# Reordering TensorE's work in an attention slot, with a row-tiled subtraction of the maximum

### Which function is being tuned?

```python
# x (8, 512, 512), ctx (8, 120, 512), mask (8, 120); N_HEADS 16, dh 32, INNER 2048
def _layernorm(x, axis=-1, eps=1e-05):
    m = jnp.mean(x, axis=axis, keepdims=True)
    v = jnp.var(x, axis=axis, keepdims=True)
    return (x - m) / jnp.sqrt(v + eps)
...
    q = heads(query @ Wq + bq) / scale
    k = heads(key @ Wk + bk)
    v = heads(value @ Wv + bv)
    scores = jnp.einsum('bhqd,bhkd->bhqk', q, k)
    scores = jnp.where(mask[:, None, None, :] == 0, NEG_INF, scores)
    attn = jax.nn.softmax(scores, axis=-1)
    ctx = jnp.einsum('bhqk,bhkd->bhqd', attn, v)
    ctx = ctx.transpose(0, 2, 1, 3).reshape(B, Qlen, HDIM)
    out = ctx @ Wo + bo
...
def _weight_quant(w):
    scale = 1.0 / jnp.clip(jnp.mean(jnp.abs(w)), 1e-05)
    return jnp.clip(jnp.round(w * scale), -1.0, 1.0) / scale
def _act_quant(x):
    scale = 127.0 / jnp.clip(jnp.max(jnp.abs(x), axis=-1, keepdims=True), 1e-05)
    return jnp.clip(jnp.round(x * scale), -128.0, 127.0) / scale
def _bitlinear(x, w):
    return jnp.einsum('bsi,oi->bso', _act_quant(x), _weight_quant(w))
...
    gate = jax.nn.silu(_bitlinear(x, w_gate))
    up = _bitlinear(x, w_up)
    return _bitlinear(gate * up, w_down)
...
    x = x + attention(_layernorm(x), ctx, ctx, mask, ...)
    x = x + ffn(_layernorm(x), w_gate, w_up, w_down)
```

### What was edited?

- The subtraction of the maxima uses 32 rows of the array per head instead of 128: `part` holds every maximum twice, the transpose so gives 128 rows, in each head's 32 rows 16 of the high and 16 of the low part, and `pick` is one 128x128 tile of signs. The four heads' products stand in four row tiles.
- From slot 5 on TensorE's order is: scores, turned x, three quarters of the output projection (of tile s-5 instead of s-4), turned maxima, its last quarter, values of slot s-1, subtraction, query of slot s+1, turned xq (of tile s-7 instead of s-6), keys and values of slot s+2.
- In slots 0 to 4 the query of slot s+1 stands before the turned maxima, in the bank `OX`, and keys and values go to `PJ`.
- The sums of absolute weights are all on ScalarE, four a slot, spread over the slot. The other engines' lists, the stores and the hand-over to the feed-forward part follow.

```diff
@@ -182,11 +182,12 @@
         x1 = sb("x1", [P, 4, X1W])
         xq = sb("xq", [P, 2, D], BF16)
         z = sb("z", [P, 4, D])
-        part = sb("part", [P, HG * 16])
-        m_neg = sb("m_neg", [P, 32])
+        part = sb("part", [P, HG, 2, 16])
+        m_all = sb("m_all", [P, 32])
+        m_hi = sb("m_hi", [P, 32], F32R)
         mm = sb("mm", [P, 32], F32R)
         spread = sb("spread", [P, 16, 32], F32R)
-        pick = sb("pick", [P, HG, P], F32R)
+        pick = sb("pick", [P, P], F32R)
         ones_row = sb("ones_row", [P, S], F32R)
         mask_rows = sb("mask_rows", [P, B, P], F32R)
...
@@ -318,13 +320,12 @@
 
             def load_abs(n):
                 if n >= 4:
-                    sp.wait_ge(w_abs_act if n % 2 else w_abs_dve, (n - 4) // 2 + 1)
+                    sp.wait_ge(w_abs_out, n - 3)
                 sp.dma_start(w_abs[:, n % 4, :], w_all[n]).then_inc(w_abs_in[n % 4], 16)
 
             def load_raw(n):
                 if n < 2:
-                    sp.wait_ge(w_abs_dve, CHUNKS // 2)
-                    sp.wait_ge(w_abs_act, CHUNKS // 2)
+                    sp.wait_ge(w_abs_out, CHUNKS)
                 else:
                     sp.wait_ge(w_round, n - 1)
                     sp.wait_ge(w_t_out, n - 1)
...
@@ -491,7 +494,6 @@
 
             def spread_max(s):
 
-                pool.wait_ge(m_hi_out, s + 1)
                 pool.wait_ge(m_lo_out, s + 1)
                 if s > 0:
                     pool.wait_ge(max_taken, s * HG)
...
@@ -524,30 +526,32 @@
 
 
             nc.gpsimd.memset(near[:], 0.0).then_inc(setup_pool, 1)
-            nc.gpsimd.memset(head_a[:], -1.0).then_inc(setup_pool, 1)
-            nc.gpsimd.memset(head_b[:], -1.0).then_inc(setup_pool, 1)
+            nc.gpsimd.memset(low_half[:], 1.0).then_inc(setup_pool, 1)
             nc.gpsimd.memset(w_sums[:], 0.0).then_inc(setup_pool, 1)
             nc.gpsimd.memset(k_hi[:, :, SK:P].bitcast(F32), 0.0).then_inc(setup_pool, 1)
             nc.gpsimd.memset(k_lo[:, :, SK:P].bitcast(F32), 0.0).then_inc(setup_pool, 1)
             nc.gpsimd.memset(ones_row[:].bitcast(F32), 1.0).then_inc(setup_pool, 1)
             nc.gpsimd.memset(mask_rows[:, :, SK:P].bitcast(F32), 2 * NEG).then_inc(setup_pool, 1)
-            done = IDENT_DONE + 8
+            done = IDENT_DONE + 7
             for k in range(8):
                 pool.wait_ge(setup_pool, done + k)
                 nc.gpsimd.affine_select(out=near[:], in_=near[:], compare_op=ALU.not_equal, fill=1.0, base=-16 * k,
                                         pattern=[[-1, 16]], channel_multiplier=1).then_inc(setup_pool, 1)
             done += 8
 
-            for half, head in ((0, head_a), (64, head_b)):
-                pool.wait_ge(setup_pool, done)
-                nc.gpsimd.affine_select(out=head[:], in_=head[:], compare_op=ALU.is_ge, fill=0.0, base=-half,
-                                        pattern=[[-16, HG]], channel_multiplier=1).then_inc(setup_pool, 1)
-                pool.wait_ge(setup_pool, done + 1)
-                nc.gpsimd.affine_select(out=head[:], in_=head[:], compare_op=ALU.is_ge, fill=0.0, base=half + 15,
-                                        pattern=[[16, HG]], channel_multiplier=-1).then_inc(setup_pool, 1)
-                done += 2
             pool.wait_ge(setup_pool, done)
-            nc.gpsimd.tensor_tensor(head_a[:], head_a[:], head_b[:], ALU.add).then_inc(setup_pool, 1)
+            nc.gpsimd.affine_select(out=low_half[:], in_=low_half[:], compare_op=ALU.is_ge, fill=0.0, base=-16,
+                                    pattern=[[-DH, HG]], channel_multiplier=1).then_inc(setup_pool, 1)
+            pool.wait_ge(setup_pool, done + 1)
+            nc.gpsimd.affine_select(out=low_half[:], in_=low_half[:], compare_op=ALU.is_ge, fill=0.0, base=31,
+                                    pattern=[[DH, HG]], channel_multiplier=-1).then_inc(setup_pool, 1)
+            pool.wait_ge(setup_pool, done + 2)
+            nc.gpsimd.tensor_tensor(low_half[:, 0:2], low_half[:, 0:2], low_half[:, 2:4], ALU.add).then_inc(setup_pool, 1)
+            pool.wait_ge(setup_pool, done + 3)
+            nc.gpsimd.tensor_tensor(is_low[:], low_half[:, 0:1], low_half[:, 1:2], ALU.add).then_inc(setup_pool, 1)
+            pool.wait_ge(setup_pool, done + 4)
+            nc.gpsimd.tensor_scalar(sign[:], is_low[:], -2.0, 1.0, ALU.mult, ALU.add).then_inc(setup_pool, 1)
+            done += 4
             pool.wait_ge(bias_in, 32)
             nc.gpsimd.tensor_scalar(bq_sb[:], bq_sb[:], DH ** -0.5, 0.0, ALU.mult, ALU.add).then_inc(setup_pool, 1)
             assert done + 2 == POOL_SETUP
...
@@ -646,16 +650,21 @@
                 mm_.then_inc(scores, 1)
 
             def turn_max(s):
-                pe.wait_ge(part_out, s * HG + HG)
-                if s >= 7:
-                    pe.wait_ge(xq_out, s - 6)
-                nc.tensor.transpose(DEN[0:HG * 16, 0:P], part[:], ident[:]).then_inc(max_turned, 1)
+                pe.wait_ge(part_out, (s + 1) * (HG + 1))
+                if s >= 8:
+                    pe.wait_ge(xq_out, s - 7)
+                elif s == 0:
+                    pe.wait_ge(q_lo_out, 1)
+                nc.tensor.transpose(DEN[:, 0:P], part[:].rearrange("p h r j -> p (h r j)"), ident[:])\
+                    .then_inc(max_turned, 1)
 
             def take_max(s):
                 pe.wait_ge(spread_out, s + 1)
                 for hl in range(HG):
-                    nc.tensor.matmul(SC[hl][:], pick[:, hl, :], spread[:].rearrange("p j t -> p (j t)"),
-                                     start=False, stop=True, skip_group_check=True).then_inc(max_taken, 1)
+                    rows = slice(hl * DH, (hl + 1) * DH)
+                    nc.tensor.matmul(SC[hl][:], pick[rows, :], spread[rows].rearrange("p j t -> p (j t)"),
+                                     start=False, stop=True, skip_group_check=True,
+                                     tile_position=(hl * DH, 0)).then_inc(max_taken, 1)
 
             def value_product(s):
                 four = s % 4
...
@@ -669,7 +678,7 @@
                 if s + 1 < NS:
                     pe.wait_ge(m_out, s + 2)
                 else:
-                    pe.wait_ge(xq_out, s - 5)
+                    pe.wait_ge(xq_out, s - 6)
                 for hl in range(HG):
                     mm_ = nc.tensor.matmul(DEN[hl * DH:(hl + 1) * DH, :], ones[0:SK, 0:DH],
                                            probs[0:SK, hl, :], start=True, stop=True, tile_position=(0, hl * DH))
...
@@ -683,15 +692,17 @@
                                               halves[:, 2 * c * P:2 * (c + 1) * P:2], ident16[:])
                 mm_.then_inc(xq_turned, 1)
 
-            def project_o(t, where):
+            def project_o(t, where, chunks=range(G)):
                 b, j = t // TT, t % TT
                 if t == 0:
                     pe.wait_ge(wo_in, 16)
-                pe.wait_ge(att_out, b * G + G)
-                for m in range(G):
+                if 0 in chunks:
+                    pe.wait_ge(att_out, b * G + G)
+                for m in chunks:
                     mm_ = nc.tensor.matmul(where[:], att_t[:, b % 2, m, j * P:(j + 1) * P], wo_sb[:, m, :],
                                            start=(m == 0), stop=(m == G - 1))
-                mm_.then_inc(o_proj, 1)
+                if G - 1 in chunks:
+                    mm_.then_inc(o_proj, 1)
 
             pe.wait_ge(setup_pool, IDENT_DONE)
             for n in range(4):
...
@@ -711,39 +722,43 @@
             def slot(s):
                 head_scores(s)
                 if s == 7:
-                    pe.wait_ge(w_abs_dve, CHUNKS // 2)
-                    pe.wait_ge(w_abs_act, CHUNKS // 2)
+                    pe.wait_ge(w_abs_out, CHUNKS)
                     nc.tensor.matmul(PJ[:, 0:CHUNKS], ones[:], w_sums[:], start=True, stop=True).then_inc(w_sum, 1)
                     pe.wait_ge(w_step, 1)
                 if s + 5 < NS:
                     if s == 0:
                         pe.wait_ge(xn_lo_out, 5)
+                    elif s <= 5:
+                        pe.wait_ge(v_out, s + 2)
                     turn_x(s + 5, PJ)
+                if s < 5:
+                    pe.wait_ge(v_out, s + 1)
+                    project_q(s + 1, OX)
+                if s >= 5:
+                    pe.wait_ge(v_out, min(s + 2, NS))
+                    if s == 31:
+                        pe.wait_ge(x1_out, 27)
+                    project_o(s - 5 if s < 31 else 27, OX, (0, 1, 2))
+                turn_max(s)
+                if s >= 5:
+                    project_o(s - 5 if s < 31 else 27, OX, (3,))
+                if s > 0:
+                    value_product(s - 1)
+                take_max(s)
+                if s + 5 < NS:
+                    pe.wait_ge(xn_lo_out, s + 6)
+                if 5 <= s < NS - 1:
+                    project_q(s + 1, PJ)
+                if s >= 7:
+                    pe.wait_ge(den_step, (s - 1) * 3 + 1)
```

(159 more changed lines are left out.)

1 line of the change is left out of this document (removed).

### Where does the old version spend its time?

The page is one execution under the profiler, slowest core; times in us unless marked ns, Lnnn a source line. Parts: engine busy times, 40 slices in busy tenths (PEclk is TensorE's granted clock), DMA queues, the critical chain, the costliest instruction groups (busy, mean ns, idle before and its releaser), DMA issues.

```text
span 834.7 us, 12917 instructions
## 1 busy us (share of the span) xinstructions
PE 780.3 (93%) x4097; PEld 422.0 (51%) x4130; DVE 577.9 (69%) x1206; ACT 482.9 (58%) x651; POOL 200.9 (24%) x320
## 2 busy tenths in 40 slices
PE   3789998999999999999999788999999999999996
PEld 2655655655555655656554233444444444444442
DVE  6377896877787777877676666666666666666663
ACT  2244453556565656565556357666666666666663
POOL 5432444343444444443132320000000000000000
PEclk9799999999999999999999899999999999999998
DMA  9445523443535253533536614445444444444443
GB/s 323 164 156 198 207 95 101 132 125 134 144 103 174 85 176 100 146 105 116 211 100 240 220 53 99 114 116 117 116 116 115 114 114 114 117 114 115 117 101 89
DMA packets 115958, 112.68 MB, mean 135 GB/s; under 512 B 73039, under 2 KB 82255, under 8 KB 115911
## 3 DMA queue, kind: packets, MB, share of 16 engines
q1 hardware_dynamic: 114144, 108.98, 44.8%
q10 hardware_dynamic: 1767, 3.10, 1.1%
HBM read 68.00 MB, written 27.28 MB: 114 GB/s over the span
## 4 chain that ended last, share of the span: by engine, by line
PE 78%; DVE 11%; DMA 5%; ACT 3%; issue 2%; POOL 1%; SPq 0%; ACTq 0%
PE bank L765 13%; PE bank L777 13%; PE bank L692 13%; PE bank L763 12%; PE bank L626 10%; DVE part L1065 8%; PE bank L667 3%; PE bank L640 3%; DMA w_abs<-in_w_all 3%; PE bank L674 3%; PE bank L657 3%; DMA x_in<-in_x 2%; DVE w_sums L1130 1%; PE bank L652 1%; PE bank L644 1%
## 5 line engine op out<-in xcount | busy, mean ns | idle before, releaser
L765 PE MATMUL bank<-w_tern,xq_b 128*128 128x512 bf16 x512 | 195.8, 382 | 1.2 <-issue 0.2
L763 PE MATMUL bank<-w_tern,xq_b 128*128 128x512 bf16 x492 | 188.2, 383 | 0.0
L1205 DVE TENSOR_TENSOR hid<-bank,gate 128x512 f32<-128x512 f32 x128 | 88.2, 689 | 102.5 <-ACT gate L945 102.5
L945 ACT ACTIVATE gate<-bank,s_gu 128x512 f32<-128x512 f32 x128 | 86.7, 678 | 104.6 <-PE bank L765 104.6
L777 PE MATMUL bank<-w_tern,hid_t 128*128 128x512 bf16 x499 | 130.1, 383 | 5.1 <-DMA hid_t<-hid_q 4.4
L692 PE MATMUL bank<-wo_sb,att_t 128*128 128x512 f32 x256 | 116.6, 599 | 0.0
L1208 DVE TENSOR_REDUCE hmax<-hid 128x1 f32<-128x512 f32 x128 | 87.8, 686 | 4.4
L1065 DVE TRANSPOSE_TENSOR_REDUCE part<-bank 128x16 f32<-128x512 f32 x128 | 80.2, 684 | 13.3 <-PE bank L644 13.3
L777 PEld LDWEIGHTS bank<-w_tern,hid_t 128*128 128x128 bf16 x512 | 50.4, 99 | 66.3 <-DMA hid_t<-hid_q 5.2
L763 PEld LDWEIGHTS bank<-w_tern,xq_b 128*128 128x128 bf16 x512 | 50.5, 99 | 62.9 <-issue 4.3
L765 PEld LDWEIGHTS bank<-w_tern,xq_b 128*128 128x128 bf16 x512 | 50.5, 99 | 61.4 <-issue 2.6
(11 more groups left out here) (104 smaller groups left out, 1196.6 us busy)
## 6 DMA issues: line engine op xcount, KB each, us to landing
w_abs<-in_w_all SPq DMA_DIRECT2D x24, 512.0 KB, 5.4
w_raw<-in_w_all SPq DMA_DIRECT2D x24, 512.0 KB, 5.0
x_d<-x SPq DMA_DIRECT2D x32, 256.5 KB, 3.0
x_b<-x_d SPq DMA_DIRECT2D x32, 256.5 KB, 3.0
x_in<-in_x SPq DMA_DIRECT2D x32, 256.0 KB, 3.7
x_res<-in_x SPq DMA_DIRECT2D x32, 256.0 KB, 4.1
out_y<-y_out SPq DMA_DIRECT2D x32, 256.0 KB, 2.0
w_d<-w_t SPq DMA_DIRECT2D x24, 256.0 KB, 5.2
```

What stands on the lines that cost most here:

```text
L763: nc.tensor.matmul(gates[:], xq_b[:, four, c, :], w_tern[:, unit_place(u), c, :], start=(c == 0), stop=(c == KC - 1))
L765: mm_ = nc.tensor.matmul(ups[:], xq_b[:, four, c, :], w_tern[:, unit_place(FU + u), c, :], start=(c == 0), stop=(c == KC - 1))
L945: nc.scalar.activation(gate[:, u % 2, :], (where or GB[u % 2])[:], ACT.Silu, scale=s_gu[:, four, 0:1])\
L1205: nc.vector.tensor_tensor(hid[:, two, cols], (where or UB[u % 2])[:], gate[:, u % 2, :], ALU.mult)\
```

### How fast was the old version?

| | |
|---|---|
| median of three runs | 835.95 us (832.2 to 837.94) |
| the profiled execution's own time, its span | 836.48 us, 834.7 us |
| mean granted TensorE clock | 0.975 |
| busy: TensorE, VectorE, ScalarE, GpSimd | 780.3, 577.9, 482.9, 200.9 us |
| the chain that ended last: TensorE, VectorE, DMA, ScalarE | 78%, 11%, 5%, 3% |
| TensorE busy in 56.90 to 103.30 us | 43.67 of 46.40 us, clock 0.89 |
| TensorE busy in 306.39 to 454.60 us | 143.92 of 148.21 us, clock 1.00 |
| TensorE busy in 500.00 to 834.70 us | 323.29 of 334.70 us, clock 0.99 |

### What was predicted before the run?

The prediction took TensorE to bound the kernel where the change acts: nearly full from slot 5 on, not full in the first slots. It summed 836 - 20 (slots 5 to 31) - 10 (five early slots) = 806 us, range 797 to 821.

### Faster or slower?

Run time went down by 5.2%.

The changed kernel takes 792.53 us (median of 4 runs, 791.84 to 793.23) against 836.35 us for the kernel before beside it. The ratio is 0.9476, 95% interval 0.9458 to 0.9493: 43.8 us less. The profiled execution has a span of 791.2 us (before: 834.7) and a mean granted clock of 0.985 (before: 0.975).

A forecast was written before the change was run, and what follows sets the result against it.

The forecast's parts named there:

- the two places of the gain: Slots 5 to 31, claimed 27 x 0.75 = 20 us; and the five early slots, claimed about 10 us.
- Steady slots: Slots 5 to 31: each claimed 0.75 us shorter than 13.54 us, 20 us over 27 slots.
- The row tiling: Subtraction of the maxima on TensorE: 1.09 us at full height to 0.40 us row-tiled, claimed 0.69 us a slot.
- The wait of 0.28 us before the turned maxima: TensorE before the turned maxima: 0.28 us wait claimed to go, covered by three quarters of an output projection.
- a tighter chain on VectorE: VectorE from the denominators to the next low part of Q: 0.2 us taken back from the gain.
- Early slots: First five slots: about 11 us each instead of 12.9 without output projection, claimed gain about 10 us.
- 9.9 less 0.97: Early slots: 9.9 us of TensorE for a slot without output projection, minus 0.97 us for tiling and removed wait.
- some waits at the lower clock: Early slots: waits kept on top of TensorE's work, bringing a slot to about 11 us; not sized separately.
- the forecast's reading of the chain: Slots 2 to 4: waits run through a late 6.78 us load of weights; Q would no longer wait for it.
- 0.75 us for slot 31: Slot 31, counted as the last of slots 5 to 31, each claimed 0.75 us shorter.

The follow-up runs named there:

- 814.3: Changed kernel with Q of the first five slots again behind the values, sums of the weights all on ScalarE: 814.28 us, ratio 0.9717.

### Why was the prediction right in direction and too small?

The forecast was 806 us with a range of 797 to 821; the kernel took 792.5 us, below the range. That it would be clearly faster was right, and so were the two places of the gain, but 30 us were forecast and 43.8 came. Of the 14 us that were missed, about 6 lie in the first slots, 4 to 5 in the steady ones and 3 behind them.

**The main cause of the outcome.** TensorE bounded the attention slots, and the change took away both work and waits of it: work by the tiling and by cheaper joins in every slot, waits above all in the first five slots, where Q is now ready before the scores that need it. Between the profiled executions (834.7 to 791.2 us) slots 0 to 5 gave 16.3 us with the moved output projection left out, slots 6 to 30 gave 24.5 us with it counted back, and slot 31 with the feed-forward part 2.8 us. In slots 8 to 29 TensorE's idle time fell from 7.2 us to 0.2 us and its busy time from 290.7 to 275.8 us. In slots 0 to 4 its idle time fell from 7.0 to 3.2 us and its busy time from 60.1 to 43.9 us (3.6 of that is the moved projection).

**Steady slots: 0.75 us each was forecast, 0.99 measured (13.54 to 12.54, mean of slots 8 to 29).** The terms:

- The row tiling was put at 0.69 us: 1.09 us for the four full-height products less 0.40 us for four 32-row products, a duration read from the scores. This was too much. With the tiling undone in the new kernel the slot is 13.05 us, so it is worth 0.51 us. The 0.40 us came from a row with other neighbours. Inside the run of scores a group of four 32-row products costs 0.23 us from its start to the next; the first and the last group of that run, next to full-height work, cost 0.34; the subtraction, a single group between other shapes, costs 0.44, against 0.93 at full height. Going from start to start would not have mended the forecast: 0.93 - 0.23 is 0.70 us, since both durations reach past the next start by about 0.16 us, which drops out of their difference. The Trainium skill, "Perfetto Trace Analysis", section "Tensor Engine Instruction (MATMUL, LD_WEIGHTS)", says that the profiler estimates TensorE's end times and does not observe them; the trace agrees, since the durations reach past the next start: a group that starts at 288.32 us and is given 1.20 us is followed by one that starts at 289.35.
- The wait of 0.28 us before the turned maxima went, as forecast.
- An order worth only that 0.28 us was too little. With the full-height subtraction in both, the new order takes the slot from 13.54 to 13.05 us: 0.49. The other 0.2 us lie in joins between instructions. The transpose of the maxima was followed by the next matmul after 0.23 us and is followed after 0.11 us now, with a quarter of the output projection behind it instead of the values; the output projection itself went from 3.58 to 3.53 us, start to start.
- I took back 0.2 us for a tighter chain on VectorE. It cost nothing: in the steady slots of the new kernel the low part of Q is ready 0.37 us before the scores that read it (297.03 + 0.72 = 297.75, scores at 298.12). TensorE's idle time of 0.2 us in all of slots 8 to 29 leaves no room for it. This was the step with no row behind it.

The too large tiling term and the two too small ones leave about 0.23 us a slot, or 5 us over slots 8 to 29.

**The strongest interaction was not in the sum.** Terms were added as if independent. The tiling alone in the old kernel left the time unchanged (836.8 us, ratio 1.000, 0.9975 to 1.0025) and brought the slot only from 13.54 to 13.38 us: it adds a copy of the maxima on VectorE ahead of a wait that was already there, which grows from 0.33 to 0.55 us, and the tiles stand behind full-height products, which costs another 0.1 us. With an order that covers this wait it is worth 0.51 us a slot and 13.4 us in all. Neither part is worth by itself what it is worth in the pair.

**Early slots: 10 us was forecast, 16.3 measured.** This is the larger miss, 6 us of the 14, and the step that failed is the waits that the forecast left in. It worked out 8.9 us of TensorE's work for a slot (9.9 less 0.97) and put the slot at 11 us because it kept "some waits at the lower clock", 2.1 us. Almost none were left: slots 1 to 3 take 9.32 us, TensorE is busy in 9.16 of them, and the granted clock is 1.00 in all of them, where before it was 0.90 over the five slots, with slots at 0.76 and at 0.85. The clock in these rows fell after the longer waits: before, TensorE sat idle for 1.33 and 1.03 us ahead of the scores of slots 2 and 4 and ran parts of these slots at 1.2 GHz (granted clock 0.76 and 0.89); ahead of slots 1 and 3 it was 0.64 us, and these ran at 2.4 GHz. After, slots 1 to 4 have no such pause and stay at 2.4 GHz. The clock's share was not measured by itself; 10% of 67.1 us is 6.7 us, and that is the most it can have given. The waits cost a lot without it: before, slots 1 and 3 ran at a granted clock of 1.00 and still took 12.8 and 12.5 us, against 9.32 now.

That the early gain came from the order and from the sums was right, and each was needed. With only the first five slots' order undone (all sums on ScalarE, three of the four in a slot ahead of Q) the kernel took 808.4 us; with only the sums undone, half of them back on VectorE at the end of a slot, it took 820.4 us. The second is as large as it is because of the place and not the engine: the same sums on the same engines, but made in the middle of the slot, took 799.9 us. At the end of a slot VectorE's first sum holds up the issue of all four loads behind it, ScalarE waits for its chunk (32.3 us in all against 5.4), and Q, though TensorE has it ready, waits in ScalarE's list behind that chunk. So the forecast's reading of the chain, a late load ahead of Q, named a real cause, but a cause that stood half hidden behind another: before, Q was itself so late that in slot 2 ScalarE waited for TensorE and not for the load. The next scores then waited 0.64 us, against 1.33 and 1.03 us where a load came last (slots 1 and 3). Each part needed the other: the new order beside the old placing of the sums made slots 0 to 4 7.2 us longer (63.5 to 70.7, the moved projection left out), beside the new placing 13.2 us shorter (60.3 to 47.1).

Before these runs I held that the order was the main thing and the sums worth at most 3 us; the 820.4 us refute that.

**What stays open.** The 2.8 us behind slot 30 were not tested. The forecast itself had 0.75 us for slot 31. From that slot's start on the granted clock was 0.90 in 453 to 505 us before and is 0.94 in 412 to 468 us now; that is at most 5.2 us lost against 3.3, so the clock can have given about 2 us of them. Nor is it shown why the tiling alone left the median unchanged, though in its profiled execution slots 8 to 29 took 3.5 us less.

### What carries over to other kernels?

Read the cost of a group of matmuls from its start to the start of the next group, and from a place where it has the same neighbours: the same four 32-row products cost 0.23 us inside a run of their kind, 0.34 at its edge and 0.44 alone. When an operation on the bounding engine gets shorter, look at which wait comes next: here the gain was 0.16 us a slot with the wait uncovered and 0.51 with it covered. Put the product whose result comes back to the same engine through two others as early in the slot as it can go, and any work that frees a buffer for a load where nothing behind it in an in-order queue is needed sooner.

### What did the runs show of the hardware?

- Four products of 32 rows in four row tiles took 0.44 us from start to the next start where four of 128 rows took 0.93 us: 2.1 times, not 4. The Trainium skill, "TensorEngine Tiling (Array Packing)", section "Theoretical Speedup", gives up to 4 times for a dimension of at most 32; the measured group is short (four products) and stands alone, between full-height products in the old order and between column-tiled and full-height ones in the new, with 0.44 us in both. Inside a run of such groups (the scores) a group of four starts every 0.23 us, which is four times faster than 0.93; at either end of that run it is 0.34.
- Sums of 128x1024 absolute values took 1.16 us on VectorE (2.33 us for two) and 1.05 us on ScalarE plus 0.19 us to read the accumulator.
- The granted clock of the first five slots was 0.82 to 0.83 in the kernels that took 814.3 and 820.4 us, 0.89 and 0.97 in those that took 808.4 and 799.9 us, and 1.00 in the new kernel. The pauses cost more than their own length: in the kernel of 808.4 us the first five slots took 13.2 us more than in the new one, of which 3.6 us were idle time of TensorE and 9.7 us more busy time for the same work; the lower clock can account for at most 6.6 us of that (11% of 60.3 us).
